# Expert stage: the bias enters the rows to be added to, one step from PSUM makes the output rows, and the first matrices come by transfer in the first half

### What does this kernel compute?

```python
rw, re = jax.lax.top_k(probs, 2)            # two experts for each token
rw = rw / jnp.maximum(rw.sum(-1, keepdims=True), 1e-12)
combine = zeros((N, 8)).at[arange(N)[:, None], re].set(rw)
out = tokens                                 # the normed rows
for e in range(8):
    h = gelu(tokens @ w1[e] + b1[e])         # 256 x 256
    y = h @ w2[e] + b2[e]                    # 256 x 256
    out = out + combine[:, e:e + 1] * y
# result: h + out
```

### What was edited?

The bias is no longer added to the product. A new step `ready` on VectorE adds share times bias into `begun_with`, the rows to be added to, in the turn before; `weigh` then takes the product straight from PSUM, multiplies by the share and adds the row, in one step per 128 rows, and TensorE waits for each half of it instead of for `y_full`. In the turns of the first half the first matrices are copied within SBUF by transfers that SyncE issues (`load_w1`), and in the second half by ScalarE as before. TensorE reads both expert numbers of the second product ahead of its wait.

```diff
+    def load_w1(sp, i, j):
+        o = j % 2
+        if isinstance(i, int) and i == 0:
+            sp.wait_ge(w_lo_done, E)
+        wait(sp, h_mm, 2 * own(i, j, -2))
+        sp.sem_inc(apart, 1)
+        for h in range(2):
+            e = expert(sp, i, j, h)
+            sp.dma_start(w1_sb[:, o, h, :].bitcast(F32),
+                         every[:, 0, bass.ds(e, 1), :].rearrange("p a n -> p (a n)").bitcast(F32))\
+                .then_inc(w1_loaded[o], 16)
...
         # SyncE, in each turn
+            if lives(i, j, 2) and not is_second(*at(i, j, 2), second):
+                load_w1(sp, *at(i, j, 2))
             if lives(i, j, STEPS):
                 load(sp, *at(i, j, STEPS), second)
...
         # TensorE
         def second(i, j):
             o = j % 2
+            of = [expert(pe, i, j, half) for half in range(2)]
             pe.wait_ge(g_lo_done, 2 * own(i, j))
-            wait(pe, y_full_done, 2 * own(i, j, -1))
             for half in range(2):
-                e = expert(pe, i, j, half)
+                e = of[half]
+                if lives(i, j, -1):
+                    pe.wait_ge(y_done, 2 * own(i, j, -1) - 1 + half)
...
         # ScalarE, in each turn
             if lives(i, j, 2):
                 high_x(act, *at(i, j, 2))
-                take_w1(*at(i, j, 2))
+                if is_second(*at(i, j, 2), second):
+                    take_w1(*at(i, j, 2))
...
         # VectorE
-        def add_b2(i, j):
-            wait(dve, y_done, own(i, j, -1))
-            for h in range(2):
-                e = expert(dve, i, j, h)
-                dve.wait_ge(y_mm, 2 * own(i, j, -1) + h + 1)
-                dve.tensor_tensor(y_full[:, halves(h), :], pair[2][:, h, :].rearrange("p (c n) -> p c n", n=D),
-                                  b2_sb[:, bass.ds(e, 1), :].to_broadcast([P, HC, D]), ALU.add)\
-                    .then_inc(y_full_done, 1)
+        def ready(i, j, second):
+            dve.wait_ge(share_here, own(i, j))
             if is_second(i, j, second):
                 dve.wait_ge(partial_loaded[j], 32 * (i + 1 - TURNS // 2))
             else:
                 dve.wait_ge(residual_done, own(i, j))
-            dve.wait_ge(share_here, own(i, j))
+            dve.sem_inc(apart, 1)
+            for h in range(2):
+                e = expert(dve, i, j, h)
+                b2_e = b2_sb[:, bass.ds(e, 1), :].rearrange("p a n -> p (a n)")
+                for c in range(HC * h, HC * h + HC):
+                    ins = dve.scalar_tensor_tensor(begun_with[:, j, c, :], b2_e, share[:, j, c:c + 1], begun_with[:, j, c, :],
+                                                   ALU.mult, ALU.add)
+            ins.then_inc(b2_added, 1)
+
+        def weigh(i, j):
+            dve.wait_ge(b2_added, own(i, j))
             wait(dve, written[j], WRITES * i if lives(i, j, -STEPS) else 0)
             for c in range(TILES):
                 if c % HC == 0:
-                    dve.wait_ge(y_full_done, 2 * own(i, j, -1) + c // HC + 1)
-                ins = dve.scalar_tensor_tensor(y_sb[:, j, c, :], y_full[:, c, :], share[:, j, c:c + 1],
-                                               begun_with[:, j, c, :], ALU.mult, ALU.add)
-            ins.then_inc(y_done, 1)
+                    dve.wait_ge(y_mm, 2 * own(i, j, -1) + c // HC + 1)
+                ins = dve.scalar_tensor_tensor(y_sb[:, j, c, :], pair[2][:, c // 2, (c % 2) * D:(c % 2) * D + D],
+                                               share[:, j, c:c + 1], begun_with[:, j, c, :], ALU.mult, ALU.add)
+                if c % HC == HC - 1:
+                    ins.then_inc(y_done, 1)
...
         def turn(i, j, second):
             if lives(i, j, -1):
-                add_b2(*at(i, j, -1))
+                weigh(*at(i, j, -1))
             if lives(i, j, 2):
                 low_x(dve, *at(i, j, 2))
+            ready(i, j, second)
             if lives(i, j, 1):
                 low_g(*at(i, j, 1))
                 take_share(*at(i, j, 1), second)
-            if lives(i, j, -1):
-                weigh(*at(i, j, -1), second)
```

More of the change, by code:

```diff
@@ L77 @@
 Tokens = namedtuple("Tokens", "sync tensor scalar vector gpsimd")
-Experts = namedtuple("Experts", Tokens._fields + ("high_weights", "low_weights", "load", "load_b2", "transposes",
+Experts = namedtuple("Experts", Tokens._fields + ("high_weights", "low_weights", "load", "load_w1", "load_b2", "transposes",
                                                   "high_x", "low_x"))
@@ L413, in turn @@
                     experts.load_b2(sp)
+                if is_last(i, j, -1):
+                    sp.wait_ge(o_mm, 2 * NB)
+                    for n in range(2):
+                        experts.load_w1(sp, 0, n)
             schedule(sp, turn)
@@ L1391, in phase2 @@
     w1_sb = sb("w1_sb", [P, 2, 2, SIDE], F32R)
-    y_full = sb("y_full", [P, TILES, D])
     g_hi = sb("g_hi", [P, 2, KC, W], F32R)
@@ L1400, in phase2 @@
     x_loaded = [sem(f"records_in{n}") for n in range(STEPS)]
-    w1_here = sem("w1_here")
+    w1_loaded, w1_here = [sem(f"w1_in{n}") for n in range(2)], sem("w1_here")
     partial_loaded = [sem(f"partial_in{n}") for n in range(STEPS)]
@@ L1405, in phase2 @@
     h_mm, gelu_done, g_hi_done, g_lo_done = sem("h_mm"), sem("gelu_done"), sem("g_hi_done"), sem("g_lo_done")
-    y_mm, y_full_done, y_done = sem("y_mm"), sem("y_full_done"), sem("y_done")
+    y_mm, b2_added, y_done = sem("y_mm"), sem("b2_added"), sem("y_done")
     written = [sem(f"written{n}") for n in range(STEPS)]
@@ L1482, in load @@
                 .then_inc(x_loaded[j], 16)
+    def load_w1(sp, i, j):
[9 more added lines that the diff above has]
+                .then_inc(w1_loaded[o], 16)
     def load_partial(sp, i, j):
-        wait(sp, y_done, own(i, j, -STEPS))
+        wait(sp, y_done, 2 * own(i, j, -STEPS))
         sp.sem_inc(apart, 1)
@@ L1543, in tensor, with first @@
     def tensor(pe):
-        def first(i, j):
+        def first(i, j, second):
             o = j % 2
-            pe.wait_ge(w1_here, 2 * own(i, j))
+            if is_second(i, j, second):
+                pe.wait_ge(w1_here, 2 * own(i, j, -NA))
+            else:
+                pe.wait_ge(w1_loaded[o], 16 * own(i, j) + 16 * (1 - o))
             pe.wait_ge(x_hi_done, 2 * own(i, j))
@@ L1585, in tensor, with turn @@
         pe.wait_ge(placed, NB + 1)
-        first(0, 0)
+        first(0, 0, False)
         pe.wait_ge(w_lo_done, 2 * E)
-        def turn(i, j, _):
+        def turn(i, j, latter):
             if lives(i, j, 2):
@@ L1592, in turn @@
             if lives(i, j, 1):
-                first(*at(i, j, 1))
+                first(*at(i, j, 1), latter)
             second(i, j)
@@ L1599, in take_w1 @@
         def take_w1(i, j):
-            wait(act, h_mm, 2 * own(i, j, -2))
+            act.wait_ge(h_mm, 2 * own(i, j, -2))
             act.sem_inc(apart, 1)
@@ L1630, in residual @@
             act.wait_ge(x_loaded[j], 32 * (i + 1))
-            wait(act, y_done, own(i, j, -STEPS))
+            wait(act, y_done, 2 * own(i, j, -STEPS))
             for c in range(TILES):
@@ L1638, in scalar @@
         high_x(act, 0, 1)
-        act.wait_ge(w_lo_done, E)
-        take_w1(0, 0)
-        take_w1(0, 1)
         gelu(0, 0)
@@ L1678, in low_g @@
                                   ALU.subtract).then_inc(g_lo_done, 1)
-        def add_b2(i, j):
-            wait(dve, y_done, own(i, j, -1))
-            for h in range(2):
-                e = expert(dve, i, j, h)
-                dve.wait_ge(y_mm, 2 * own(i, j, -1) + h + 1)
-                dve.tensor_tensor(y_full[:, halves(h), :], pair[2][:, h, :].rearrange("p (c n) -> p c n", n=D),
-                                  b2_sb[:, bass.ds(e, 1), :].to_broadcast([P, HC, D]), ALU.add)\
-                    .then_inc(y_full_done, 1)
-        def weigh(i, j, second):
+        def ready(i, j, second):
+            dve.wait_ge(share_here, own(i, j))
             if is_second(i, j, second):
@@ L1725, in vector @@
         schedule(dve, turn)
-        add_b2(TURNS - 1, STEPS - 1)
-        weigh(TURNS - 1, STEPS - 1, True)
+        weigh(TURNS - 1, STEPS - 1)
     def gpsimd(pool):
@@ L1737, in turn @@
                 pool.sem_inc(first_landed, 4)
-            pool.wait_ge(y_done, own(i, j))
+            pool.wait_ge(y_done, 2 * own(i, j))
             pool.sem_inc(apart, 1)
@@ L1746, in gpsimd @@
         schedule(pool, turn)
-    return Experts(sync, tensor, scalar, vector, gpsimd, high_weights, low_weights, load, load_b2, transposes, high_x,
+    return Experts(sync, tensor, scalar, vector, gpsimd, high_weights, low_weights, load, load_w1, load_b2, transposes, high_x,
                    low_x)
```

### What does the profiler show before the change?

The page is one execution under the profiler, slowest core; times in us unless marked ns, Lnnn a source line. Parts: engine busy times, 40 slices in busy tenths (PEclk is TensorE's granted clock), DMA queues, the critical chain, the costliest instruction groups (busy, mean ns, idle before and its releaser), DMA issues. The chain is left out here.

```text
span 1475.4 us, 32790 instructions
## 1 busy us (share of the span) xinstructions
PE 1313.8 (89%) x8946; PEld 1200.4 (81%) x8947; DVE 1168.4 (79%) x3308; ACT 708.3 (48%) x1345; POOL 797.6 (54%) x811
## 2 busy tenths in 40 slices
PE   6899999999999999999999957888888888888884
PEld 5688888888888888888888857888888888888884
DVE  3689989998999999898989886666676776777774
ACT  1223232323232222313132467888899967767761
POOL 1246666666666575656666653444445445445445
PEclk9899999999999999999999978998999999999997
DMA  9402211121212121212121464344444566666652
GB/s 310 138 30 69 67 66 67 60 74 56 78 52 81 48 85 44 89 44 81 52 72 49 144 213 132 118 128 133 125 143 140 166 208 207 201 204 207 202 185 86
DMA packets 74088, 171.58 MB, mean 116 GB/s; under 512 B 14704, under 2 KB 24208, under 8 KB 73360
## 3 DMA queue, kind: packets, MB, share of 16 engines
q1 hardware_dynamic: 47856, 97.44, 22.9%
q0 software_dynamic: 26176, 73.47, 13.1%
HBM read 97.42 MB, written 84.90 MB: 124 GB/s over the span
## 5 line engine op out<-in xcount | busy, mean ns | idle before, releaser
L1346 POOL DMA_INDIRECT records<-rec,place_of x256 | 267.9, 1047 | 116.0 <-issue 68.5
L1579 PE MATMUL pair<-every,g_hi 128*128 x1152 | 239.8, 300 | 82.0 <-issue 64.4
L1579 PEld LDWEIGHTS pair<-every,g_hi 128*128 128x128 f32 x1152 | 196.0, 203 | 94.6 <-issue 94.5
L1742 POOL DMA_INDIRECT partial<-raw,row_of x144 | 138.9, 965 | 175.8 <-DVE raw L1702 141.1
L748 ACT ACTIVATE kt_sb<-pair,key_scale 128x256 f32<-128x256 f32 x128 | 50.2, 476 | 376.8 <-PE pair L527 376.8
L1559 PE MATMUL pair<-x_hi,w_sb 128*128 128x256 f32 x1152 | 226.3, 289 | 3.1 <-issue 3.1
L1742 POOL DMA_INDIRECT out<-raw,row_of x144 | 138.5, 962 | 138.9 <-DVE raw L1702 85.4
L1559 PEld LDWEIGHTS pair<-x_hi,w_sb 128*128 128x128 f32 x1152 | 186.0, 193 | 3.5 <-issue 3.5
L1677 DVE TENSOR_TENSOR g_lo<-pair,g_hi 128x512 fp32r<-128x512 f32 x144 | 92.7, 686 | 99.2 <-ACT g_hi L1625 95.9
L1579 PE MATMUL pair<-every,g_lo 128*128 x576 | 170.4, 296 | 0.0
L1686 DVE TENSOR_TENSOR y_full<-pair,b_sb 128x512 f32<-128x512 f32 x144 | 99.6, 692 | 82.8 <-DVE raw L1702 47.7
(11 more groups left out here) (202 smaller groups left out, 3317.3 us busy)
## 6 DMA issues: line engine op xcount, KB each, us to landing
x_in<-records SPq DMA_DIRECT2D x144, 272.0 KB
raw<-partial SPq DMA_DIRECT2D x72, 256.0 KB, 3.6
x_sb<-x_fm SPq DMA_DIRECT2D x32, 512.0 KB, 3.6
records<-rec,place_of POOLq DMA_INDIRECT x258, 2.4
raw<-w SPq DMA_DIRECT2D x16, 256.0 KB, 5.8
records<-pads SPq DMA_DIRECT2D x2, 1904.0 KB, 13.3
records<-pads SPq DMA_DIRECT2D x14, 272.0 KB, 4.0
partial<-raw,row_of POOLq DMA_INDIRECT x144
```

The source lines that it names most:

```text
L1346: pool.indirect_dma_start(records, bass.IndirectOffsetOnAxis(ap=place_of[:, j, n, c:c + 1], axis=0), rec[:, j, c, :], None).then_inc(scatt ...
L1579: mm = pe.matmul(dst, x[:, o, k, c * P:(c + 1) * P], w, start=(n == 0), stop=(n == 3 * KC - 1))
L1742: pool.indirect_dma_start(dst, bass.IndirectOffsetOnAxis(ap=row_of[:, j, c:c + 1], axis=0), y_sb[:, j, c, :], None).then_inc(written[j], 16)
```

### How fast was the old version?

| | before |
|---|---|
| time, median of 3 runs | 1484.03 us |
| profiled execution, own time | 1477.26 us |
| its span | 1475.4 us |
| TensorE busy, share of span | 1313.8 us, 89% |
| VectorE busy | 1168.4 us, 79% |
| ScalarE busy | 708.3 us, 48% |
| GpSimd busy | 797.6 us, 54% |
| bytes moved, mean rate | 171.58 MB, 116 GB/s |

### Did it help?

Run time went down by 5.0%.

| | before | after |
|---|---|---|
| time, median | 1479.86 us (4 runs, 1469.71 to 1514.81) | 1401.37 us (4 runs, 1400.57 to 1402.54) |
| ratio after / before, 95% interval | | 0.9504 [0.9449, 0.956] |
| profiled execution, own time | 1477.26 us | 1400.57 us |
| its span | 1475.4 us | 1398.6 us |
| TensorE busy | 1313.8 us, 89% | 1295.9 us, 93% |

Ratios, here and in the experiments, are taken over undisturbed runs alone and medians over all, so a ratio is not the quotient of two medians. A second set of runs of the whole change gave 1401.96 us and 0.9501 [0.9436, 0.9566].

The account below looks back on a forecast made before the run. ScalarE was taken to bound the first half, a loop of waits through VectorE and TensorE the second. Turns of 7.2 us save 36 x 0.8 + 36 x 0.65 = 52 us off 1484: 1432 us, 1405 to 1466.

Parts of the forecast that it names:

- The loop: Second half: rows weighed, next bias added, then second product; TensorE idled 1.40 us in it.
- What was to leave the loop: Second half: some 3.5 us leave a loop spanning two turns, more than the 1.0 us a turn TensorE can give.
- The first half is held by ScalarE: First half: ScalarE, busy 119.28 of 130 us or 7.3 us a turn, sets the turn of 8.0 us.
- the two copies that leave it: First half: two copies of 1.05 us leave ScalarE, which falls to about 5.2 us a turn.
- The turn after: Both halves: turns of 7.2 us expected after the change, from 8.0 and 7.9 us.
- near 7 us a turn with its reads of expert numbers: VectorE: 5.6 us busy a turn becomes about 5.9, and near 7 with reads of expert numbers.
- 6.9 to 7.0 us busy: TensorE before: busy for 7.0 us of each first-half turn and 6.9 us of each second-half turn.
- in place of 23: Second half's gain: 36 turns x 0.65 us.
- 29 forecast: First half's gain: 36 turns x 0.8 us.
- The fear: Transfers within SBUF at half rate: turns of 10 us, 49 us more, 1533 us; slower by over 2% had 0.05.
- 3.3 us were forecast: Copies as transfers: 1.05 MB a turn at 317 GB/s full share add 3.3 us to 3.4 us of engine time.

### Why was the prediction right in direction and too small?

**The size.** The forecast was 1432 us, 1405 to 1466 us, for a kernel of 1484 us: a gain of 52 us. The change took 0.9504 of the time of before, a gain of 74 us on those 1484, near the far end of the range; its own median, 1401.37 us, lies 4 us below the range.

**The loop was the cause, and the main one.** The prediction named a loop of waits for the second half: VectorE weighs the rows of one turn, then takes the next product out of PSUM, and only then can TensorE go on. That is what was measured. With nothing changed but the place of the four weighing steps in VectorE's order (behind the low parts of x, no longer between the low parts of g and the emptying of PSUM) the kernel fell from 1476.76 to 1406.92 us, a ratio of 0.9533 [0.9466, 0.96], against 0.9504 [0.9449, 0.956] for the whole change. The joined step from PSUM and its release by halves add about 13 us to that: 1393.39 us with the bias in the rows and the one step alone. What was to leave the loop, 3.5 us, left it: from the start of the weighing to a buffer that TensorE could write took 4.37 us in one turn before (1199.47 to 1203.84), and takes half of the weighing's 1.64 us after.

**"The first half is held by ScalarE" failed.** ScalarE was busy for 7.3 of 8.0 us a turn before, and the prediction gave the first half's gain to the two copies that leave it. With the copies left on ScalarE and the rest of the change made, first-half turns still fell to 7.18 us, from 8.35 us in the same stretch and 7.76 us at full clock, and the kernel to 1393.75 us. With only the copies moved to transfers, turns took 7.89 us, no less than before at full clock, and the kernel 1.0184 [1.0085, 1.0284] of the time of before. An engine at 92% inside a loop of waits was not the bound; the loop held both halves, and ScalarE's load is the floor behind it, at 7.2 us.

**The turn after was mis-sized: 7.2 us were forecast for both halves.** It came from VectorE, put near 7 us a turn with its reads of expert numbers. VectorE's busy time was about right (5.8 us a turn in the second half, 5.9 forecast), but there the reads ran beside its other work: it had no idle time in front of the new bias steps there, and waited only for ScalarE's high parts. TensorE sets the turn, at 6.61 us with no gap. It was also put too high, at 6.9 to 7.0 us busy from the profile of before, where its busy time included matmuls drawn out by gaps (the first behind a gap counts 0.38 us, the same one in an unbroken row 0.28) and, in the first half, by the lower clock (0.97). The second half so gave 36 x 1.25 = 45 us in place of 23. The first half gave 39 us in its turns and lost 9 at its start, 30 us against 29 forecast. That this half came out as forecast is luck: the cause was another, and the loss at the start was not foreseen.

**The transfers were neither the danger nor a gain.** The fear was that copies within SBUF run at half the rate of other transfers, which would have made turns of 10 us. The queue's 135.20 MB took 31.3% of 16 engines' 1398.6 us, against 97.44 MB and 22.9% of 1475.4 us before: 37.76 MB in 99.9 us, or 378 GB/s at full share and 2.8 us a turn, where 3.3 us were forecast. They take the first half below ScalarE's floor, to 6.67 us a turn with late reads of the expert numbers, but the gain is lost again at the start of the stage, where the third turn's transfer stands behind 21 stores of padding rows and TensorE waits 14.6 us for it: 1392.85 us with the transfers and late reads, 1393.39 us without the transfers.

**Reading both expert numbers ahead of the wait, a part of the change to which the prediction gave no term of its own, costs about 9 us.** With the reads put back behind the wait, and the rest of the change kept, the kernel took 1392.85 us (0.945 of before) against 1401.96 us (0.9501), and first-half turns took 6.67 us against 7.04. With PSUM free 1.2 us ahead of TensorE nothing is won by early reads in the second half (6.6 us a turn either way); in the first half, with the transfers running, one takes 614 ns in place of 350, and two in a row, as read from one turn, leave the second product 0.38 us late.

**The clock, which the prediction left out, is part of what the loop cost.** Before, TensorE's granted clock between 930 and 1090 us was 0.93, a mixture of its levels of 2.4 and 1.2 GHz; the turn took 8.35 us there and 7.76 us in a stretch at 1.00. After, the clock is 1.00 in that stretch. The stage's first 60 us, with TensorE idle for 28% of the time before and 39% after, ran at 0.80 and 0.76; after was back at 1.00 right behind them, before only from 1050 us on. The Trainium skill, "TensorE: Matmul & The Clock Gate", section "A second HAM failure mode: psum-queue depth-cycling", tells of a kernel whose clock swings because TensorE idles briefly between groups while it cycles through PSUM; the clock of 0.93 in before's first half and of 1.00 in after agrees, but before's second half does not: it stayed at 1.00 with about 1 us of idle time ahead of each second product. That the gaps made the clock fall was not tested apart from the loop.

### What carries over to other kernels?

Where several engines show regular gaps, follow one buffer round the loop and ask which steps stand between its last reader and its next writer without having to: moving one such step elsewhere in its engine's order, at no cost in work, gave 70 of 75 us here. A high busy share inside such a loop does not name the bound; leave the load and shorten the loop, or take the load alone away, and see. The Trainium skill, "Perfetto Trace Analysis", section "Optimization Strategy", takes consistent bubbles as a possible sign of too few buffers; here the second product kept its one PSUM buffer, and the gap ahead of it in the second half, about 1 us a turn before, was 0.17 us a turn with the order alone and is gone with the joined step.

### What did the runs show of the hardware?

- Reads of a register from SBUF slowed down while copies within SBUF ran: a median of 614 ns for TensorE against 312 ns in the second half of the same run, and 350 ns in the first half with the transfers taken back. SyncE's reads of the same table had a median of 277 ns meanwhile, so not every engine's slowed alike. The second half's transfers had a share of 0.79 of the DMA engines' time against 0.87, so the share alone hardly explains it; what in the copies does was not tried.
- The same code of the second half took 7.86 us a turn at a granted clock of 1.00 before, and 8.75 us at 0.89 in the kernel that had only the transfers added to its first half. Runs of the kernel with the loop spread from 1469.71 to 1514.81 us, those of the kernel without it from 1400.57 to 1402.54 us.
